# Experts' down products with the weights stationary, their result transposed back, and outputs and a weight split moved between the products of h

## The edit

For experts 0 to 6, blocks of the down weight are stationary and the 288 slots of h move. The result is y transposed; ScalarE copies it from PSUM to `yT`, and TensorE transposes it back into the PSUM banks that held it, after the first up chunk of the next expert. Expert 7 keeps the old form. VectorE makes the output blocks of the expert before between the products and low parts of h (blocks 0 and 1 around the first chunk, block 2 after the second product) and no longer all three ahead of the first. The high part of the next gate weight is made after the first chunk of h and its low part after the second; both stood before the end of the fourth. The gathered rows have four buffers where they had three, and the tiles of the overflow path, which find room in tiles of the attention, give the memory for `yT`. The definitions of semaphores and of the constant `XR = 4` are left out here.

```diff
@@ -101,7 +101,7 @@
         tile_expert = sb("tile_expert", [1, OVER], I32)
         tiles_used = sb("tiles_used", [1, 1], I32)
 
-        xg = sb("xg", [P, 3, NB, COLS])
+        xg = sb("xg", [P, XR, NB, COLS])
         fx = sb("fx", [P, NB, D])
         fxT_hi = sb("fxT_hi", [P, KD, CAP], F32R)
         fxT_lo = sb("fxT_lo", [P, KD, CAP], F32R)
...
@@ -110,15 +110,11 @@
         hT_hi = sb("hT_hi", [P, KI, WX], F32R)
         hT_lo = sb("hT_lo", [P, KI, WX], F32R)
         yo = sb("yo", [P, 2, NB, D])
+        yT = sb("yT", [P, KD, CAP])
 
         ow = w_raw[:, 0, :, :]
         ox = sb("ox", [P, COLS])
         og = sb("og", [P, 1])
-        of = sb("of", [P, D])
-        ofT = sb("ofT", [P, KD, P])
-        oh_ = sb("oh_", [P, I])
-        ohT = sb("ohT", [P, KI, P])
-        oy = sb("oy", [P, D])
 
         row = sb("row", [P, T, ROWW])
         ctx_sb = sb("ctx_sb", [P, RC, 2, E + D])
...
@@ -127,6 +123,11 @@
         xcT = sb("xcT", [P, KD, 2 * P])
         probs = sb("probs", [P, 2, P])
         probsT = sb("probsT", [P, 2, P])
+        of = nxc[:, 0, 0, :]
+        ofT = nxc[:, 0, 1, :].rearrange("p (k t) -> p k t", k=KD)
+        oh_ = nxc[:, 1, :, :].rearrange("p a n -> p (a n)")
+        ohT = xcT[:, :, :].rearrange("p a n -> p (a n)").rearrange("p (k t) -> p k t", k=KI)
+        oy = probs[:, :, :].rearrange("p a n -> p (a n)")
         bn1 = sb("bn1", [P, 2, 2, 6])
         mv1 = sb("mv1", [P, 4, 2, 2])
         ve1 = sb("ve1", [P, 4, 2])
...
@@ -453,14 +455,14 @@
 
             def gather(e):
 
-                if e >= 3:
-                    pool.wait_ge(y_ready, NB * (e - 2))
+                if e >= XR:
+                    pool.wait_ge(y_ready, NB * (e - XR + 1))
                 for b in range(NB):
                     n, at = ROWS[b], NB * e + b
                     pool.indirect_dma_start(
-                        xg[0:n, e % 3, b, :], None, table,
+                        xg[0:n, e % XR, b, :], None, table,
                         bass.IndirectOffsetOnAxis(ap=slot_idx[0:n, at:at + 1], axis=0),
-                        bounds_check=TOK - 1, oob_is_err=False).then_inc(gathered[e % 3][b], 16)
+                        bounds_check=TOK - 1, oob_is_err=False).then_inc(gathered[e % XR][b], 16)
 
             def scatter(e):
 
...
@@ -472,13 +474,13 @@
                         yo[0:n, e % 2, b, :], None, bounds_check=TOK - 1,
                         oob_is_err=False).then_inc(stored[e % 2], 16)
 
-            for e in range(3):
+            for e in range(XR):
                 gather(e)
             used = overflow_tiles(pool)
             for e in range(E - 1):
                 scatter(e)
-                if e + 3 < E:
-                    gather(e + 3)
+                if e + XR < E:
+                    gather(e + XR)
 
             def first():
                 pool.wait_ge(o_gates, 16)
...
@@ -658,15 +660,23 @@
             for b in range(NB):
                 normalised(0, b)
                 first_hi(b)
+            def evacuate_y(e):
+
+                act.wait_ge(down_done, 2 * e + 2)
+                wait(act, back_done, e)
+                act.activation(yT[:, :, :], pf_y[:, :, 0:CAP], ACT.Copy).then_inc(yT_ready, 1)
+
             for e in range(E):
                 more = e + 1 < E
+                if e > 0:
+                    evacuate_y(e - 1)
                 for i in range(KI):
                     silu(KI * e + i)
                     if more and i < NB:
                         normalised(e + 1, i)
-                    if more and i == NB:
+                    h_hi(KI * e + i)
+                    if more and i == 0:
                         split_hi(e + 1, 0)
-                    h_hi(KI * e + i)
                 if more:
                     x_hi(e + 1)
                     split_hi(e + 1, 1)
...
@@ -939,19 +949,18 @@
                 dve.tensor_tensor(hT_lo[:, n % KI, 0:CAP], h[:, n % 2, :], hT_hi[:, n % KI, 0:CAP].bitcast(F32),
                                   ALU.subtract).then_inc(hlo_ready, 1)
 
-            def output(e):
-
-                for b in range(NB):
-                    if e + 1 == E:
-                        dve.wait_ge(down_done, 2 * e + b + 1)
-                    elif b != 1:
-                        dve.wait_ge(down_done, 2 * e + (1, 2, 2)[b])
-                    if b == 0:
-                        wait(dve, stored[e % 2], 16 * NB * (e // 2))
-                    n, r = ROWS[b], xg[:, e % 3, b, :]
-                    g = slot_gate[0:n, NB * e + b:NB * e + b + 1]
-                    dve.scalar_tensor_tensor(yo[0:n, e % 2, b, :], down_to(e, b)[0:n, :], g, r[0:n, 0:D],
-                                             ALU.mult, ALU.add).then_inc(y_ready, 1)
+            def output(e, b):
+
+                if e + 1 == E:
+                    dve.wait_ge(down_done, 2 * e + b + 1)
+                else:
+                    dve.wait_ge(back_done, e + 1)
+                if b == 0:
+                    wait(dve, stored[e % 2], 16 * NB * (e // 2))
+                n, r = ROWS[b], xg[:, e % XR, b, :]
+                g = slot_gate[0:n, NB * e + b:NB * e + b + 1]
+                dve.scalar_tensor_tensor(yo[0:n, e % 2, b, :], down_to(e, b)[0:n, :], g, r[0:n, 0:D],
+                                         ALU.mult, ALU.add).then_inc(y_ready, 1)
 
             for m in range(2):
                 split_lo(0, m)
...
@@ -974,18 +983,21 @@
                     split_lo(0, 2)
             for e in range(E):
                 more = e + 1 < E
-                if e > 0:
-                    output(e - 1)
                 for i in range(KI):
-                    if more and i == KI - 1:
+                    product(KI * e + i)
+                    if e > 0 and i < 2:
+                        output(e - 1, 2 * i)
+                    h_lo(KI * e + i)
+                    if e > 0 and i == 0:
+                        output(e - 1, 1)
+                    if more and i == 1:
                         split_lo(e + 1, 0)
-                    product(KI * e + i)
-                    h_lo(KI * e + i)
                 if more:
                     x_lo(e + 1)
                     split_lo(e + 1, 1)
                     split_lo(e + 1, 2)
-            output(E - 1)
+            for b in range(NB):
+                output(E - 1, b)
 
             def first():
                 i = mark(dve.tensor_tensor(past[:, :, :], iota_t[:, :].unsqueeze(2).to_broadcast([1, OVER, E]),
...
@@ -1238,26 +1250,45 @@
                     i = pe.matmul(bank[:, 0:CAP], hi, fxT_lo[:, k, :], start=False, stop=(k == KD - 1))
                 i.then_inc(ready, 1)
 
-            def down(e):
+            def down_transposed(e):
 
                 pe.wait_ge(wlo_ready, 3 * e + 3)
                 wait(pe, y_ready, NB * e)
-                last = e + 1 == E
-                blocks = ((0,), (1,), (2,)) if last else ((0, 1, 2),)
-                for group in blocks:
+                for k in range(KI):
+                    pe.wait_ge(hlo_ready, KI * e + k + 1)
+                    for d in range(KD):
+                        at = slice(k * D + d * P, k * D + (d + 1) * P)
+                        hi, lo, y = w_hi[:, e % RING, 2, at], w_lo[:, e % RING, 2, at], pf_y[:, d, 0:CAP]
+                        pe.matmul(y, hi, hT_hi[:, k, 0:CAP], start=(k == 0), stop=False)
+                        pe.matmul(y, lo, hT_hi[:, k, 0:CAP], start=False, stop=False)
+                        i = pe.matmul(y, hi, hT_lo[:, k, 0:CAP], start=False, stop=(k == KI - 1))
+                        if k == KI - 1:
+                            i.then_inc(down_done, 1)
+
+            def back(e):
+
+                pe.wait_ge(yT_ready, e + 1)
+                for b in range(NB):
+                    for d in range(KD):
+                        i = pe.transpose(down_to(e, b)[0:ROWS[b], d * P:(d + 1) * P],
+                                         yT[:, d, b * P:b * P + ROWS[b]], ident[:, :])
+                i.then_inc(back_done, 1)
+
+            def last_down():
+
+                e = E - 1
+                pe.wait_ge(wlo_ready, 3 * e + 3)
+                pe.wait_ge(y_ready, NB * e)
+                for b in range(NB):
+                    y, t = down_to(e, b), slice(b * P, (b + 1) * P)
                     for k in range(KI):
                         pe.wait_ge(hlo_ready, KI * e + k + 1)
                         at = slice(k * D, (k + 1) * D)
                         hi, lo = w_hi[:, e % RING, 2, at], w_lo[:, e % RING, 2, at]
-                        for b in group:
-                            y = down_to(e, b)
-                            t = slice(b * P, (b + 1) * P)
-                            pe.matmul(y, hT_hi[:, k, t], hi, start=(k == 0 and (last or b != 1)), stop=False,
-                                      skip_group_check=True)
-                            pe.matmul(y, hT_hi[:, k, t], lo, start=False, stop=False, skip_group_check=True)
```

(22 more changed lines are left out.)

## What the kernel has to compute

```python
x = x + tanh(g_xattn) * attention(layernorm(x), ctx, mask)
xn = layernorm(x)                                 # 2048 tokens x 256
route = sigmoid(xn @ router_w)                    # 8 experts
max_ind, max_prob = argmax(route), max(route)
for e in range(8):                                # gate_w, up_w: 256 x 512; down_w: 512 x 256
    h = silu(xn @ gate_w[e]) * (xn @ up_w[e])
    out = out + where(max_ind == e, h @ down_w[e], 0)
x = x + tanh(g_ffn) * out * max_prob
```

## Baseline

| what | value |
|---|---|
| median of 3 runs | 163.42 us (162.23 to 163.64) |
| profiled execution, its own time | 161.36 us |
| its span in the profile | 159.6 us |
| TensorE busy | 145.4 us, 91% |
| VectorE busy | 109.6 us, 69% |
| ScalarE busy | 96.3 us, 60% |
| GpSimd busy | 74.8 us, 47% |

### One profiled run, no edit

One profiled execution on the slowest core, in us unless ns is written; L12 is line 12 of the kernel. 1 busy time (PEld: TensorE's weight loads), 2 busy tenths in 40 slices (PEclk: granted clock), 3 DMA queues, 4 the chain that ended last, 5 costly groups with the idle time before them and its releaser, 6 DMA issues.

```text
span 159.6 us, 3192 instructions
## 1 busy us (share of the span) xinstructions
PE 145.4 (91%) x1065; PEld 127.5 (80%) x1065; DVE 109.6 (69%) x286; ACT 96.3 (60%) x222; POOL 74.8 (47%) x120
## 2 busy tenths in 40 slices
PE   7998999997969699999999999999999999999830
PEld 2687999994344279999999999999999999999830
DVE  0835999888879915597597597597597596696420
ACT  3328888867597536585586586576576576564200
POOL 7955454703306773005825825826726726006070
PEclk9999999999999959999999999999999999999995
DMA  3895686599991189048268268258258111001020
GB/s 99 249 342 169 162 229 179 165 291 313 324 259 43 46 305 343 1 140 274 85 180 269 88 174 274 83 161 300 65 175 295 61 35 54 4 0 68 4 72 6
DMA packets 21893, 25.48 MB, mean 160 GB/s; under 512 B 2378, under 2 KB 16722, under 8 KB 21872
## 3 DMA queue, kind: packets, MB, share of 16 engines
q1 hardware_dynamic: 19376, 20.99, 43.5%
q0 software_dynamic: 2048, 4.22, 8.2%
q10 hardware_dynamic: 448, 0.02, 0.2%
HBM read 21.27 MB, written 4.47 MB: 161 GB/s over the span
## 4 chain that ended last, share of the span: by engine, by line
PE 27%; DVE 24%; ACT 18%; issue 15%; DMA 9%; SPq 3%; POOL 1%; POOLq 1%; ACTq 0%; DVEq 0%
DVE h L934 8%; ACT w_hi L615 7%; DVE yo L953 5%; DVE w_lo L913 5%; ACT hT_hi L646 5%; PE ps_s L1065 4%; DMA rows_by_token<-row 3%; DMA row<-in_x 3%; PE ps_r L1098 3%; PE pf_u L1236 3%; PE ps_w L1050 2%; ACT fxT_hi L635 2%; DMA xg<-rows_by_token,slot_idx 2%; PE pf_u L1238 2%; PE pf_u L1237 2%
## 5 line engine op out<-in xcount | busy, mean ns | idle before, releaser
L470 POOL DMA_INDIRECT out<-yo,slot_idx x24 | 23.3, 969 | 47.9 <-DVE yo L953 42.8
L460 POOL DMA_INDIRECT xg<-rows_by_token,slot_idx x24 | 28.3, 1180 | 13.7 <-issue 13.7
L913 DVE TENSOR_TENSOR w_lo<-w_raw,w_hi 128x1024 fp32r<-128x1024 f32 x24 | 28.7, 1222 | 6.8 <-ACT w_hi L615 6.8
L646 ACT ACTIVATE hT_hi<-h 128x288 fp32r<-128x288 f32 x32 | 14.2, 444 | 28.8 <-DVE h L934 27.6
L1255 PE MATMUL pf_y<-w_hi,hT_hi 128*128 128x256 f32 x92 | 26.4, 287 | 0.5 <-DVE hT_lo L939 0.5
L939 DVE TENSOR_TENSOR hT_lo<-h,hT_hi 128x288 fp32r<-128x288 f32 x32 | 14.7, 459 | 16.4 <-ACT hT_hi L646 16.4
L1258 PE MATMUL pf_y<-w_hi,hT_lo 128*128 128x256 f32 x92 | 25.8, 280 | 0.0
L1257 PE MATMUL pf_y<-w_lo,hT_hi 128*128 128x256 f32 x92 | 25.8, 280 | 0.0
L615 ACT ACTIVATE w_hi<-w_raw 128x1024 fp32r<-128x1024 f32 x24 | 24.4, 1049 | 0.0
L1236 PE MATMUL pf_u<-fxT_hi,w_hi 128*128 128x288 f32 x64 | 20.0, 312 | 0.6
L1236 PE MATMUL pf_g<-fxT_hi,w_hi 128*128 128x288 f32 x64 | 20.2, 315 | 0.1
(11 more groups left out here) (183 smaller groups left out, 307.8 us busy)
## 6 DMA issues: line engine op xcount, KB each, us to landing
w_raw<-in_gate_w SPq DMA_DIRECT2D x8, 512.0 KB, 3.5
w_raw<-in_up_w SPq DMA_DIRECT2D x8, 512.0 KB, 4.5
w_raw<-in_down_w SPq DMA_DIRECT2D x8, 512.0 KB
row<-in_x SPq DMA_DIRECT2D x8, 256.0 KB, 4.3
ctxT<-in_ctx_t SPq DMA_DIRECT2D x16, 128.0 KB, 3.5
ctx_sb<-in_ctx SPq DMA_DIRECT2D x8, 256.0 KB, 3.9
rows_by_token<-row SPq DMA_DIRECT2D x1, 1032.0 KB, 10.7
rows_by_token<-row SPq DMA_DIRECT2D x1, 774.0 KB, 5.9
```

Of the source, the lines that this page charges most:

```text
L460: pool.indirect_dma_start(xg[0:n, e % 3, b, :], None, table, bass.IndirectOffsetOnAxis(ap=slot_idx[0:n, at:at + 1], axis=0), bounds_check= ...
L470: pool.indirect_dma_start(out_v, bass.IndirectOffsetOnAxis(ap=slot_idx[0:n, at:at + 1], axis=0), yo[0:n, e % 2, b, :], None, bounds_check= ...
L646: act.activation(hT_hi[:, n % KI, 0:CAP], h[:, n % 2, :], ACT.Copy).then_inc(hhi_ready, 1)
L913: dve.tensor_tensor(w_lo[:, s, m, :], w_raw[:, e % RAW, m, :], w_hi[:, s, m, :].bitcast(F32), ALU.subtract).then_inc(wlo_ready, 1)
```

## Forecast, written ahead of the run

The prediction took a ScalarE-VectorE chain to bound the expert loop, at about 10.8 us after the change, a little above TensorE. Six steady periods each lose 1.05 us, 6.3 us in all, giving 157.1 us, range 154.8 to 160.4.

## On the chip

Change in run time: -3.5%.

| | before | after |
|---|---|---|
| median | 162.33 us (161.95 to 163.64, 6 runs) | 157.95 us (155.28 to 159.53, 6 runs) |
| ratio | | 0.965, 95% interval 0.956 to 0.974 |
| profiled span | 159.6 us | 153.5 us |
| TensorE, VectorE, ScalarE busy | 145.4, 109.6, 96.3 us | 138.9, 110.7, 99.8 us |
| period of the expert loop | 11.90 us | 10.99 us |

The ratio compares fast executions alone, while the medians count all of them. Executions of the changed kernel lie over 4 us apart, and in the eight traces of this document the row split of the second expert starts anywhere from 66.71 to 69.72 us. The period is the distance between the starts of two row splits, (139.18 - 67.79) / 6 before and (132.67 - 66.71) / 6 after.

A forecast was written before the change was run, and what follows sets the result against it.

The forecast's parts named there:

- the chain and not TensorE held the loop: Expert loop: row splits recur every 11.90 us, bound by ScalarE and VectorE in turn; TensorE's own work about 11.1 us.
- the outputs would leave the chain: Three outputs (1.17 us) before the first product of h move into VectorE's waits for ScalarE, worth about 1.15 us.
- the gate split is worth nothing: The split of the next gate weights still delays a product of h, now the third, so nothing was credited.
- the down product would lower TensorE's work: Down products fall from about 4.3 to 3.2 us, six transposes add about 0.57 us: TensorE 11.1 to about 10.6 us.
- the first and the last expert would cancel: Outside the six steady periods: first expert's earlier gate split and last expert's added transposes were taken to cancel.
- The strongest way to the other side: Copy of y, transposes, first output become serial in seven experts: about 0.5 us each, near 167 us; slower by over 1%: 0.06.

## Looking back

### Why the prediction was right

The main cause of the gain is the order of VectorE's and ScalarE's work, not the new form of the down product. Before, the loop ran at 11.90 us per expert on a chain between ScalarE and VectorE, while TensorE needed 11.23 us. Taking the outputs out from ahead of the first product of h, alone, brought the period to 11.41 us; the early gate split on top of it, to 11.23 us, where TensorE became the limit; the down product with the weights stationary, on top of both, took TensorE out of the way again, and the period came to 10.99 us.

The steps of one expert in the steady loop, in us. Each row is read from the starts of one period, so its sum can differ by some hundredths from the mean period. A row split is ScalarE's high part of the gathered rows, and h the hidden values of the expert, of which VectorE forms four chunks by a product each:

| kernel | row split to first product of h | from there to next row split | sum |
|---|---|---|---|
| before | 5.07 | 6.83 | 11.90 |
| gate split moved alone | 5.07 | 6.83 | 11.90 |
| outputs moved alone | 4.06 | 7.35 | 11.41 |
| outputs and gate split moved, old down product | 4.39 | 6.85 | 11.24 |
| all changes | 4.05 | 6.96 | 11.01 |
| all changes, eight down products fewer | 4.05 | 6.88 | 10.93 |
| new down product alone | 5.83 | 6.82 | 12.65 |

Point by point:

- That the chain and not TensorE held the loop: shown. With twelve of the 36 down products per expert left out of the kernel before, the period stayed at 11.90 us. TensorE only waited more.
- That the outputs would leave the chain, worth about 1.15 us: the direction is shown, the size is not. Moved alone they gave 0.49 us. The first product of h came 1.01 us sooner, but 0.52 us was lost behind it, where two outputs now stand between the first and the second product and the late gate split still delays the last.
- That the gate split is worth nothing: true alone (11.90 us, no change), not true behind the other move. There it took the second step from 7.35 to 6.85 us; TensorE, with the old products, gave the first step 0.33 us more, so that the period fell by 11.41 - 11.23 = 0.18 us. Too much for the outputs and nothing for the gate split partly cancel in the forecast, and that is luck.
- That the down product would lower TensorE's work from 11.1 to 10.6 us and the chain would then hold at about 10.8 us, a little above TensorE: the order is right, and both sizes are too small. TensorE's own work came to 10.8 us, mainly because six transposes cost 0.66 us and not 0.57, and there are two groups per expert: 0.57 us is the distance from the first transpose to the product behind the group, whose successor then starts 0.22 instead of 0.13 us later. The chain came to 10.99 us. That it holds the loop, although TensorE is busy in nearly all of it, is shown by leaving out eight down products per expert, about 1.06 us of TensorE's work: the period fell by only 0.06 us, to 10.94 us. One period gained 0.905 us instead of 1.05 us, six of them 5.4 us instead of 6.3 us.
- That the first and the last expert would cancel: not shown. The last expert lost 0.42 us. The part up to the second expert's row split was 1.08 us shorter in the profiled executions, but the end of this part lies up to 3 us apart in the traces, in which the granted clock ahead of it and the landing of the gathered rows differ too. No share of the 1.08 us was isolated for the early gate split.
- That the forecast of 157.1 us lies so near the 157.95 us measured is in part luck too. It took 6.3 us from 163.42 us, the median of three runs; six runs of the same kernel gave 162.33 us. The medians fell by 4.4 us.
- The strongest way to the other side, a serial row of copy, transposes and outputs, was real in part: with the new down product and the order left as before, the period rose to 12.67 us and the time to 167.05 us against 163.96 us (ratio 1.020, 1.009 to 1.031). Transposes and outputs stood in the row, the copy did not, and it cost 0.77 us per expert, where the prediction had 0.5. In the changed kernel the moved outputs keep it from happening, since the first product of h no longer waits for them.

The medians do not separate the full change (157.95 us) from both moves with the old down products (157.65 us, in another set of runs); the 0.24 us per period that the down product gives, less 0.42 us at the end, is about 1 us and rests on the traces.

### What to carry to other kernels

An engine that is busy 99% of a stretch need not hold it: the test is to take work from it and see whether the period moves. Here it did not move in the kernel before, and by only 0.06 us in the changed one. In a loop of engines that work in program order, first look for work that stands ahead of the piece that others wait for, and put it where that engine waits anyway. A cheaper form on one engine that adds a round trip through another (here copy and transposes back) should be made only after its consumer has been taken off the chain; made alone, it cost 0.77 us per expert.

### What the runs showed of the hardware

Transposes overlap, so their mean time is not their price. This is the group of the changed kernel that transposes y back, 66 to 133 us (count, then busy us and mean ns of one):

```profile
L1273 PE MATMUL pf_y<-ident,yT 128*128 128x128 f32 (+1 forms) x36 | 4.9, 272 | 0.0
```

The mean is 272 ns, but six take 0.66 us in the chain, 0.11 us each. The Trainium skill ("TensorE: Matmul & The Clock Gate", Part 4: PE-mode transpose) gives about 275 ns for a bf16 transpose of 128x128 inside one kernel. As the duration of one the trace agrees, here for fp32; as the cost in a row of them it does not.

The granted clock fell early in some of the traces. Between 10 and 20 us it was 0.66 of full speed on average in three of the eight (the kernels with the outputs moved alone, with the gate split moved alone, and the changed kernel with fewer products) and 1.00 in the other five, although all kernels do the same attention there. TensorE had been busy for 8.4 to 8.5 of the 10 us ahead of it in the three, and for 8.2 to 8.9 us in the five. The level below the full 2.4 GHz is 1.2 GHz, so the mean of 0.66 holds some time at either. The last row split of the first expert started at 58.27 to 58.96 us in the three and at 56.12 to 57.34 us in the five. Between 70 and 130 us the granted clock was 1.00 in all of them but the kernel before with fewer products, where it was 0.98.
